# A transformer layer: the maxima of the query norms read earlier, and the second gate/up weight set made in one go

## What was changed

Three orders of work change, and nothing of what is computed. (1) In attention VectorE takes the two maxima of the next head's norms at units 9 and 10 (ahead of that unit's mask or sum) instead of 10 and 11, and makes the first rotation product of the second query half at unit 10 instead of 8. (2) ScalarE takes the zero point off the second gate/up set (q = 1) right behind the first two evictions of set 0, ahead of the first two silus instead of behind them. (3) VectorE makes the sums of that set between the combinations of set 0, two behind c12 and three behind the next two additions, instead of all five at the end; TensorE waits in set 1 product by product for just the sums that each needs.

```diff
@@ tensor
         for k in (3, 7, 6):
             product(0, k)
-        for q in range(1, NSET):
+        for k, pieces in zip(PLACE, (2, 2, 3, 3, 3, 4, 5)):
+            e.wait_ge(ws_done, 5 + pieces)
+            product(1, k)
+        for q in range(2, NSET):
             e.wait_ge(ws_done, 5 * (q + 1))
             for k in PLACE:
                 product(q, k)
@@ scalar
             keep(q, 5, 1, h_done, s5_done)
+            if q == 0:
+                dequantize(1, 0)
+                dequantize(1, 1)
             if q % 2 == 0:
                 if q == 0:
                     s.wait_ge(r_out[1], 16 * OWN // 2)
@@
                 silu(q // 2, 1, 0)
-            if q == 0:
-                dequantize(1, 0)
-                dequantize(1, 1)
             if q + 2 < NSET:
@@ vector
             h, u = U // NH, U % NH
-            if h + 1 < HEADS and u in (10, 11):
-                max_q(2 * h + 2 + (u == 11))
+            if h + 1 < HEADS and u in (9, 10):
+                max_q(2 * h + 2 + (u == 10))
             if U < NU:
                 mask_or_sum(U)
@@
                     part_q(3, a)
-                elif u == 8:
+                elif u == 10:
                     part_q(0, b)
                 elif u == 11:
                     part_q(1, b)
@@
             v.tensor_tensor(cs[1].ap(), cs[1].ap(), m[3], ALU.add).then_inc(c12_done, 1)
+            if q == 0:
+                weight_piece(1, 0)
+                weight_piece(1, 1)
             v.wait_ge(c21_done, q + 1)
@@
             v.tensor_tensor(cs[3].ap(), cs[1].ap(), t, ALU.add).then_inc(h_done, 1)
+            if q == 0:
+                for i in range(2, 5):
+                    weight_piece(1, i)
             if up:
@@
                 gated(q, 3, c22_done, 1)
-            if q == 0:
-                next_set(0)
```

## The program it belongs to

```python
# x: [4, 2048, 2048] fp32; 16 query heads in 4 groups, head width 128; HID = 5632
def attn(x, w_aq, w_ak, w_av, w_ao):
    q = rope(einsum('bim,ghmd->bghid', x, w_aq))
    k = rope(einsum('bim,gmd->bgid', x, w_ak))
    v = einsum('bim,gmd->bgid', x, w_av)
    s = einsum("bghid,bgjd->bghij", q * 128**-0.25, k * 128**-0.25)     # causal mask: -1e30 above the diagonal
    p = softmax(s)
    return einsum('bghid,ghdm->bim', einsum('bghij,bgjd->bghid', p, v), w_ao)

def ffn(x, wq_gate, s_gate, wq_up, s_up, wq_down, s_down):
    W = lambda wq, s: (wq.astype(float32) - 128.0) * s[:, None]
    return (silu(x @ W(wq_gate, s_gate).T) * (x @ W(wq_up, s_up).T)) @ W(wq_down, s_down).T

x = x + attn(layernorm(x), ...)
x = x + ffn(layernorm(x), ...)
```

## Where the time went without the edit

| | |
|---|---|
| median of 3 runs | 1471.24 us (1469.56 to 1471.36) |
| the profiled execution | 1471.4 us, span of its slowest core 1469.6 us |
| TensorE busy | 1384.6 us, 94% of the span |
| VectorE, ScalarE, GpSimd busy | 848.4, 633.9, 125.6 us |
| chain that ended last | PE 88%, DMA 4%, ACT 3%, DVE 2%, issue 2% |
| attention, one head | 19.2 us (same instruction of two heads, from the chain of waits) |
| granted clock, 618 to 625 us / 625 to 634 us | 0.62 / 0.92 |
| granted clock, 639 to 645 us / 645 to 655 us | 0.62 / 1.00 |
| one zero-point shift of half a set (ScalarE, L696) | 1991 ns |
| one sum of a weight set (VectorE, L929) | 686 ns |
| one maximum of norms (VectorE, L849) | 683 to 692 ns |
| transfers of the second set | issued at 613.8 and 614.3 us, landed 8.8 and 12.6 us after |

### One profiled run, no edit

How to read it: one execution, slowest core, us unless ns; L and a number is a source line. 1 busy time by engine, 2 the same in 40 slices (tenths; PEclk the granted TensorE clock), 3 DMA queues, 4 the chain that set the end, 5 groups by cost and what they waited for, 6 DMA issues and landing times.

```text
span 1469.6 us, 21177 instructions; the slowest of 8 cores (1465.3 to 1469.6 us)
## 1 busy us (share of the span) xinstructions
PE 1384.6 (94%) x6792; PEld 655.9 (45%) x6928; DVE 848.4 (58%) x1464; ACT 633.9 (43%) x762; POOL 125.6 (9%) x208
## 2 busy tenths in 40 slices
PE   2589999999999899889999999999999999999998
PEld 2245444444444444434444444444444444444443
DVE  3575456666666435667878787878787513131313
ACT  5566157777777434445454555555555100000000
POOL 0000011111111000000000000000010000000000
PEclk9989999999999999989999999999999999999999
DMA  9942033332210744454444444444444747576662
GB/s 243 250 142 42 3 58 59 58 58 52 49 31 1 169 147 139 115 86 89 89 86 87 87 87 87 86 87 87 87 87 86 163 84 165 104 159 112 143 118 70
DMA packets 40138, 145.20 MB, mean 99 GB/s; under 512 B 4960, under 2 KB 5088, under 8 KB 35808
## 3 DMA queue, kind: packets, MB, share of 16 engines
q0 software_dynamic: 24768, 90.19, 35.2%
q1 hardware_dynamic: 15264, 53.66, 11.8%
HBM read 217.23 MB, written 16.78 MB: 159 GB/s over the span
## 4 chain that ended last, share of the span: by engine, by line
PE 88%; DMA 4%; ACT 3%; DVE 2%; issue 2%; SPq 0%; DVEq 0%; ACTq 0%
PE ps L536 36%; PE ps L573 21%; PE ps L490 7%; PE ps L393 7%; PE ps L374 4%; DMA a_xst<-x_kv 4%; PE ps L444 3%; PE ps L422 3%; PE ps L359 3%; PE ps L455 2%; ACT a_PT L676 2%; DVE s_qmx L849 1%; PE ps L339 1%; PE ps L452 0%; PE ps L505 0%
## 5 line engine op out<-in xcount | busy, mean ns | idle before, releaser
L536 PE MATMUL ps<-c_x2T,d_ws 128*128 128x512 bf16 x1380 | 319.6, 382 | 8.3 <-DVE d_ws L929 4.8
L573 PE MATMUL ps<-e_wd,d_gu 128*128 128x512 bf16 x1380 | 302.6, 379 | 1.5
L536 PE MATMUL ps<-d_xs,d_ws 128*128 128x512 bf16 x1034 | 241.2, 380 | 1.1
L536 PEld LDWEIGHTS ps<-c_x2T,d_ws 128*128 128x128 bf16 x1408 | 138.4, 98 | 175.3 <-issue 11.5
L696 ACT ACTIVATE d_ws<-d_ws,s_zpv 128x2048 bf16<-128x2048 bf16 x88 | 171.0, 1991 | 104.9 <-DMA d_ws<-w_gu 104.9
L573 PEld LDWEIGHTS ps<-e_wd,d_gu 128*128 128x128 bf16 x1408 | 137.7, 98 | 166.1
L676 ACT ACTIVATE a_PT<-ps,s_nbq 128x1024 bf16<-128x1024 f32 x192 | 168.8, 899 | 62.2 <-PE ps L422 57.8
L536 PEld LDWEIGHTS ps<-d_xs,d_ws 128*128 128x128 bf16 x1056 | 103.5, 98 | 125.4 <-issue 1.4
L929 DVE TENSOR_TENSOR d_ws<-d_ws 128x1024 bf16<-128x1024 bf16 x220 | 138.0, 686 | 17.0 <-ACT d_ws L696 17.0
L973 DVE TENSOR_SCALAR e_wd<-e_wd 128x2048 bf16<-128x2048 bf16 x44 | 30.3, 694 | 196.8 <-DMA e_wd<-w_d 192.2
L393 PE MATMUL ps<-a_xlT,a_wq 128*128 128x512 bf16 x496 | 129.4, 379 | 1.3 <-DVE s_qmx L849 0.5
(11 more groups left out here) (84 smaller groups left out, 1297.5 us busy)
## 6 DMA issues: line engine op xcount, KB each, us to landing
d_ws<-w_gu POOLq DMA_DIRECT2D x88, 512.0 KB, 8.0
e_wd<-w_d POOLq DMA_DIRECT2D x44, 512.0 KB, 5.6
a_xst<-x_kv SPq DMA_DIRECT2D x16, 1024.0 KB, 17.8
a_wq<-w_q POOLq DMA_DIRECT2D x16, 512.0 KB, 6.5
a_wo<-w_o POOLq DMA_DIRECT2D x16, 512.0 KB, 8.8
c_xo<-x_kv SPq DMA_DIRECT2D x8, 1024.0 KB, 8.0
r_buf<-c_rt SPq DMA_DIRECT2D x8, 1024.0 KB, 5.3
e_rsl<-r_buf SPq DMA_DIRECT2D x32, 256.0 KB, 7.3
```

Of the source, the lines that this page charges most:

```text
L536: mm = e.matmul(bank(m_bank(q, k)), wset[q % 3].ap()[:, w0 + c * 128:w0 + (c + 1) * 128], moving[k](c), start=(c == 0), stop=(c == 7))
L573: return e.matmul(bank(DBANK[t]), guT[hc].ap()[:, t * 128:(t + 1) * 128], wd[i % 5].ap()[:, hh * 512:(hh + 1) * 512], start=(hc == 0), sto ...
```

## Expected

The prediction took TensorE to set the pace where the change touches; 1471.2 - 11.3 (attention) - 6.8 (gate/up) = 1453.1 us. It forecast 1453.5 us, range 1451.0 to 1459.5.

## Timing with the edit

Run time went down by 1.2%.

The kernel with the change took 1453.53 us (median of 4 runs, 1452.33 to 1453.85), against 1471.3 us for the kernel before on the same chip: 17.8 us less, a ratio of 0.988 with a 95% interval of 0.9863 to 0.9897.

A forecast was written before the change was run, and what follows sets the result against it.

The forecast's parts named there:

- the forecast's own sum: Whole kernel: 1471.2 less 11.3 us in attention and 6.8 us in gate/up gives 1453.1 us.
- TensorE sets the pace in both places: Attention and gate/up: TensorE heads the chain of waits and is busy for 94% of the span.
- The first maximum holds the second norm product 0.77 us a head: Attention: VectorE takes this maximum only behind a rotation product (0.69 us) and a mask, so TensorE waits 0.77 us.
- The sum of 11.3 us for 15 heads: Attention: the stops before the second norm product go, counted as 15 x 0.75 = 11.3 us.
- The rotation product can go two units on: Attention: sum, mask and bias shift about as much as TensorE gains, leaving it some 0.3 us to spare.
- The stop of 4.8 us in gate/up: Start of the second gate/up set: TensorE's 4.76 us wait, laid to ScalarE's late zero point, goes wholly.
- The 2.0 us of slow clock behind it: Gate/up: the first two products behind the stop take 5.49 us instead of about 3.5; this 2.0 us goes.
- The gate/up term: Gate/up: stop and slow clock together, 4.8 + 2.0 = 6.8 us saved.
- the attention term: Attention: 11.3 us saved over 15 heads.
- The strongest way to the other side: Attention: displaced rotation product delays the next values, each head keeps 0.77 and pays 0.69 us more; 1474.8 us; slower 0.03.

## Afterwards

### Why the prediction was right

The kernel took 1453.53 us where 1453.5 was forecast, and the forecast's own sum was 1453.1. The main cause of the 17.8 us is that 15 stops of TensorE in attention, one a head, all but went: with the maxima and the rotation product moved and gate/up as before, the stage between the first scores and the output projection went from 305.0 to 293.4 us, 11.6 us less. The second is the end of one stop at the start of the second gate/up set with the slow clock behind it: with the second weight set made early and attention as before, gate/up went from 547.9 to 541.2 us.

**TensorE sets the pace in both places.** Borne out. At the 15 stops the second norm product came 12.1 us sooner in all, and the stage is 11.6 us shorter; about 0.4 us went back to two short waits inside it, one for a sum and one for masked values. No later stage gave anything back: output projection and down differ by 0.1 us or less.

**The first maximum holds the second norm product 0.77 us a head, and starts earlier by the rotation product's place.** The sum of 11.3 us for 15 heads came out at 11.6. One step in it was off: the maximum was to be done just before TensorE is ready, and TensorE was taken as ready at the end of the product ahead, 0.38 us behind its start. In fact it is ready 0.22 us behind it, as back to back matmuls start that far apart, and the second norm product starts at 0.34 us, where it had started at 1.15. It still starts 0.15 us behind the end of the first maximum in every head. So the maximum remains what releases it, and some 0.12 us a head are left, 1.8 us in 15 heads by an estimate from these starts. The account of what the maximum waited for was coarser than it looked. With the maxima moved and the rotation product left in place the stage lost only 2.8 us; with the rotation product moved and the maxima left, 3.2; with both, 11.6. The two orders cover for each other: in the first case the rotation product (0.69 us) stands ahead of the maximum, in the second the mask, which waits for ScalarE's exponential and starts 0.72 us behind the sum. Only with the maximum directly behind the sum does the stop all but go. The forecast took both away at once, and so it did not need this.

**The rotation product can go two units on, since the second maximum is also earlier.** Borne out, with the reason sharper than stated. The forecast left TensorE some 0.3 us to spare for the values that the next head needs; in the changed kernel the sum behind the maximum ends 0.28 us ahead of its product in most heads, and 0.14 us ahead in one, where TensorE lost 0.2 us. With the first maximum early and the second left at its old unit, the stage took 297.1 us, 3.7 more than with both. The prediction watched only those values (sum, mask, bias); what bound there was the bank: the next head's query projection writes the bank that the second maximum reads, and started 0.14 us behind its end, 0.45 us or more behind the product ahead instead of 0.22 (14 x 0.23 = 3.2 of the 3.7 us). It was free with the second maximum a unit earlier.

**The stop of 4.8 us in gate/up.** It went wholly. The second set's transfers had landed when ScalarE wanted them or within 1.2 us of it, the two sums that its first product needs ended 1.2 us ahead of that product's start, and TensorE passed from set to set with no gap. The cause that the prediction gave, the zero point that ScalarE takes off late, is the smaller part of it. With the zero point early, TensorE waiting sum by sum and the sums left behind the last combination, a stop of 2.15 us stayed. TensorE waited there for the second sum, and the fifth ended 1.8 us later; the kernel before had waited for the fifth. So by an estimate from these rows the earlier zero point took some 0.8 us off the 4.8, the waiting sum by sum 1.8, and the place of the sums the last 2.2, which needs the early zero point, since the sums read what ScalarE has shifted. No run has the first two apart.

**The 2.0 us of slow clock behind it.** Here the size was a bit high. The term is real: the granted clock was 0.55 over 6 us behind a stop of 4.76 us, the first two products took 4.99 to 5.81 us instead of 3.45, and without the stop the clock held 0.99 to 1.00. The forecast took it from one core, 5.49 us; the median of the cores of the kernel before is 5.14, so that the term is 1.7 us in the median and not 2.0. The stop itself cost 4.9 us from start to start. With the second weight set made early and attention as before the stage gained 6.7 us, of which these two are 6.6. In the whole change it gained 6.0, against 6.8 in the sum. The difference lies ahead of the stop that goes, in the slow clock behind another one that all kernels here have: TensorE waits 4.1 us for the last normalised rows, and what follows runs slowly for a while. From the first transposition behind that wait to the fourth product of the first set the kernel before took 8.44 us (median of the cores, 8.06 to 9.65), the kernel with only gate/up changed 8.35, the whole change 9.08 (8.50 to 9.47), and the kernel with only attention changed 9.40. So 0.64 us of the gain were lost there, and 6.6 - 0.64 is the 6.0. The work of the stretch and the wait ahead of it are the same in all four; what differs is how long the clock stayed low. Over the 10 us behind the wait the granted clock was 0.56 on a core of the whole change that took 9.47 us, and 0.66 on one that took 8.50. Why it stayed low for longer there is open: no run varied it by itself, each kernel has one profiled execution, and the medians were 8.48 with only the maxima moved, 8.24 with only the rotation product moved, and 8.96 with the second maximum left late. The Trainium skill (TensorE: Matmul & The Clock Gate, "HAM oscillation — how this bites in real kernels") says that idle gaps of the engine are what brings the lower clock back in real kernels; the rows agree for the stops of 4.1 and 4.76 us, and show that one of 2.15 us left the clock at 1.00.

**The total.** The gate/up term fell 0.8 us short of its 6.8 and the attention term was 0.3 us over its 11.3, and the start of the kernel, which the change does not touch, was 1.1 us shorter in the median of the cores. That the time met the forecast to 0.03 us is chance; the two terms, each right to within a microsecond, are not. The strongest way to the other side, a rotation product that delays the next head, did not come up: with that product moved alone the stage was 3.2 us shorter, and no wait for mask, sum or bias had grown; in the whole change such waits took back some 0.4 us of 12.1.

### What to carry to other kernels

Where a small product shares a bank with another, read the queue of the engine that frees the bank entry by entry: the reader of the bank has to stand in front of all that waits for something else, and taking one of two obstacles away brings little (2.8 or 3.2 us here, against 11.6 for both). A stop of TensorE is priced with what its clock does behind it, a term of 1.5 to 2.4 us here that differs between cores and needs a range of its own. At the seam between two stages look at the orders of all engines, and at how much the waiting engine waits for: here ScalarE's order, VectorE's order and TensorE's wait for all five sums, where its first product needed two, each kept part of the stop. And read a stop of TensorE by the starts of its matmuls: a row of waits that is gone can hide a rest, 0.12 us a head here.

### What the runs showed that was not expected

- A stop of TensorE of 2.15 us left the granted clock at 1.00 and the next sixteen matmuls at 3.46 us; behind one of 4.76 us they took 4.99 to 5.81 us. Shortening a stop can thus give back the whole cost of the clock before it gives back the whole stop: 2.6 us of stop taken away made the stage 4.35 us shorter.
- The same stop of 4.76 us costs a different amount behind it on the cores of one run (with only attention changed, 5.69 and 5.13 us for the same two products), and the gate/up stage of the kernel before spreads over 2.4 us between its cores (547.4 to 549.8), that of the kernel with only gate/up changed over 0.5 (540.8 to 541.3).
- VectorE's instructions stand closer together than their durations say: the maximum starts 0.34 us behind the start of a sum of 0.42 us, and 0.60 us behind that of a rotation product of 0.68 us. The Trainium skill (VectorE: DVE Perf Modes, "The DRAIN you can't avoid") says that the next instruction does not start until the pipe is empty, and that one which is not held starts earlier; the rows here show about 0.08 us of overlap each time.
